# Reordering the hand-over from cross attention to a routed layer

## The diff under test

GpSimd holds the low part of the fourth piece until the last row scores exist. VectorE makes the low parts of the last mixed values and of block 0's rows before the second weight piece; it ranks the last batch before it adds its base rows; it changes the order of a bias and two low parts later. TensorE turns the first key of block 0 before the fourth projection. In the last quad of heads, ScalarE makes the high parts of the third quad's probabilities before the last third of the exponentials, VectorE inverts the second sums before their low parts, and TensorE turns these probabilities between two halves of an output product. No operation is added or removed, beside GpSimd's new wait.

```diff
--- before.py
+++ after.py
@@ -1006,6 +1006,8 @@
             split_low(1)
             split_low(2)
             out_stat(NB - 1)
+
+            pool.wait_ge(scored_row, NB)
             split_low(3)
             layer1_over(pool)
             gather_rows(1)
@@ -1327,8 +1329,9 @@
                     copy(hi[:, 2 * g:2 * g + 2, :].rearrange("p h t -> p (h t)"),
                          (f_O, f_T)[g][:]).then_inc(fo_hi_done, 1)
 
-            def score_exps(n):
-                for i, (heads, col) in enumerate(SCORE_TILES):
+            def score_exps(n, tiles=range(3)):
+                for i in tiles:
+                    heads, col = SCORE_TILES[i]
                     width = W // heads
                     tile_ = scores_of(n)[i]
                     act.wait_ge(f_maxed, 3 * n + i + 1)
@@ -1354,8 +1357,9 @@
                 if n == 0:
                     for j in range(NJ):
                         v_high_rows(PROJECTIONS.index(("v", 1)), j)
-            score_exps(FQ - 1)
+            score_exps(FQ - 1, range(0, 2))
             probs_high(FQ - 2)
+            score_exps(FQ - 1, range(2, 3))
             mixed_high(FQ - 2)
             split_high(split_early(FQ - 1))
             probs_high(FQ - 1)
@@ -1746,9 +1750,9 @@
                     hT_hi[:, i % NJ].rearrange("p c t -> p (c t)")).then_inc(hT_lo_done, 1)
 
             split_low(0)
-            split_low(1)
             o_low(STEPS - 1)
             h_low(0)
+            split_low(1)
             split_low(2)
             add_residual(NB - 1)
             x1_statistics(NB - 1)
@@ -1757,8 +1761,8 @@
             split_low(3)
             out_norm(NB - 1)
             row_scores(NB - 1)
+            rank(NB - 1, b_rank)
             base_rows(NB - 1)
-            rank(NB - 1, b_rank)
 
             def bias(r, u):
                 dve.wait_ge(f_projected, r + 1)
@@ -1823,17 +1827,17 @@
             rotate(0, 0, 0)
             add_rotated(0, 0, 0)
             take_rows(1, 0)
+            bias(2, bias_use(2, 0))
             fk_low(0, 0)
             value_low(1, 0)
-            bias(2, bias_use(2, 0))
             rotate(2, ROPED.index((2, 0)), 0)
             layer1_over(dve)
             weigh(1, h_sel[1][:], ln1_row[:])
             add_rotated(2, ROPED.index((2, 0)), 0)
             bias(3, bias_use(3, 0))
             h_low(1)
+            fk_low(1, 0)
             rotate(3, ROPED.index((3, 0)), 0)
-            fk_low(1, 0)
             add_rotated(3, ROPED.index((3, 0)), 0)
 
             take_rows(0, 1)
@@ -1928,8 +1932,8 @@
             mask_scores(FQ - 1, 1)
             mask_scores(FQ - 1, 2)
             invert(FQ - 1, 0)
+            invert(FQ - 1, 1)
             probs_low(FQ - 2)
-            invert(FQ - 1, 1)
             invert(FQ - 1, 2)
             mixed_low(FQ - 2)
             dve.wait_ge(f_rows_loaded, 32)
@@ -2235,8 +2239,8 @@
             pe.wait_ge(picks_made, NB)
             find_places(1)
             project_tile(2, 0, lambda: find_rows(1))
+            turn_fk(0, 0)
             project_tile(3, 0)
-            turn_fk(0, 0)
             turn_h(1)
             turn_fk(1, 0)
 
@@ -2358,8 +2362,9 @@
             turn_queries(FQ - 1)
             attend_out(FQ - 3, 0)
             score_quad(FQ - 1)
-            attend_out(FQ - 3, 1)
+            attend_out(FQ - 3, 1, range(0, 2))
             turn_probs(FQ - 2)
+            attend_out(FQ - 3, 1, range(2, QUAD))
             mix_quad(FQ - 2)
             turn_probs(FQ - 1)
             attend_out(FQ - 2, 0)
```

## The computation

```python
x = x + cross_attention(layernorm(x), ctx, mask, Wq, bq, Wk, bk, Wv, bv, Wo, qn_w, kn_w)
h = layernorm(x)
scores = einsum('btd,d->bt', h, w_router)
_, idx = top_k(scores, k)           # k = 16 of 128 rows in each batch
idx = sort(idx)
sel = h[b, idx].reshape(256, 512)   # pos = idx.reshape(256)
a = rms_norm(sel, ln1_w)
q = rope(a @ wq + bq); kk = rope(a @ wk + bk); v = a @ wv + bv
x1 = sel + softmax(causal(q @ kk.T / sqrt(128))) @ v @ wo
h2 = rms_norm(x1, ln2_w)
processed = x1 + silu(h2 @ w_gate) * (h2 @ w_up) @ w_down
g = sigmoid(scores[b, idx])
out = x + h.at[b, idx].set(g * processed + (1 - g) * sel)
```

## Where the time went without the edit

| what | before |
|---|---|
| time, median of 3 (lowest to highest) | 803.06 us (800.67 to 803.45) |
| the profiled execution: time, span | 804.6 us, 802.6 us |
| TensorE matmul busy | 751.9 us, 94% |
| VectorE busy | 601.7 us, 75% |
| GpSimd busy | 590.0 us, 74% |
| ScalarE busy | 530.8 us, 66% |
| mean granted TensorE clock | 0.989 of full speed |

### Profiler output for the unedited kernel

One profiled execution on the slowest core, in us unless ns is written; L12 is line 12 of the kernel. 1 busy time (PEld: TensorE's weight loads), 2 busy tenths in 40 slices (PEclk: granted clock), 3 DMA queues, 4 the chain that ended last, 5 costly groups with the idle time before them and its releaser, 6 DMA issues. The chain is left out here.

```text
span 802.6 us, 14053 instructions
## 1 busy us (share of the span) xinstructions
PE 751.9 (94%) x3672; PEld 623.9 (78%) x3672; DVE 601.7 (75%) x1051; ACT 530.8 (66%) x1854; POOL 590.0 (74%) x621
## 2 busy tenths in 40 slices
PE   5999989999999999999999999999776889989997
PEld 4888867788888888888888888888654678867885
DVE  4778757798898898898888889887777677854122
ACT  4454447888888888888888788878651355645440
POOL 2777665688888888888888888887863387657981
PEclk9999999999999999999999999999999799999999
DMA  8777753445545545545544554544565355322620
GB/s 255 216 225 216 232 175 106 102 97 133 136 104 136 137 108 128 137 114 124 134 121 121 131 130 113 136 116 109 133 244 177 121 180 174 117 101 102 205 77 27
DMA packets 125328, 113.35 MB, mean 141 GB/s; under 512 B 12336, under 2 KB 90544, under 8 KB 125168
## 3 DMA queue, kind: packets, MB, share of 16 engines
q1 hardware_dynamic: 124720, 111.13, 49.5%
q0 software_dynamic: 576, 1.84, 0.7%
HBM read 64.16 MB, written 17.30 MB: 101 GB/s over the span
## 5 line engine op out<-in xcount | busy, mean ns | idle before, releaser
L991 POOL TENSOR_TENSOR wp_lo<-raw,wp_hi 128x512 fp32r<-128x512 f32 x88 | 113.3, 1326 | 31.5 <-ACT wp_hi L1057 31.5
L1988 PE MATMUL b_y<-wo_hi,oT_hi 128*128 128x512 f32 x256 | 103.7, 405 | 10.4 <-DVE oT_lo L1394 10.4
L1162 ACT ACTIVATE p_row<-s_row,neg_max 128x128 f32<-128x128 f32 x256 | 100.0, 398 | 17.8 <-DVE neg_max L1509 17.5
L1990 PE MATMUL b_y<-wo_hi,oT_lo 128*128 128x512 f32 x256 | 101.3, 396 | 0.0
L1989 PE MATMUL b_y<-wo_lo,oT_hi 128*128 128x512 f32 x256 | 101.2, 395 | 0.0
L1988 PE MATMUL b_q<-wq_hi,xT_hi 128*128 128x512 f32 x244 | 96.1, 394 | 0.0
L1989 PE MATMUL b_q<-wq_lo,xT_hi 128*128 128x512 f32 x244 | 95.6, 392 | 0.0
L1990 PE MATMUL b_q<-wq_hi,xT_lo 128*128 128x512 f32 x244 | 95.4, 391 | 0.0
L949 POOL TENSOR_TENSOR pT_lo<-raw,pT_hi 128x512 fp32r<-128x512 f32 x60 | 78.4, 1306 | 15.6 <-ACT pT_hi L1057 15.4
L1169 ACT ACTIVATE p_row<-p_row,p_inv 128x128 f32<-128x128 f32 x248 | 78.8, 390 | 1.9 <-DVE p_inv L1524 1.9
L1077 ACT ACTIVATE sq_junk<-q_row 128x128 bf16<-128x128 f32 x256 | 75.2, 295 | 2.3 <-DVE q_row L1480 2.3
(11 more groups left out here) (379 smaller groups left out, 2306.9 us busy)
## 6 DMA issues: line engine op xcount, KB each, us to landing
raw<-raw SPq DMA_DIRECT2D x240, 64.0 KB, 2.2
raw<-q_nrm SPq DMA_DIRECT2D x120, 64.0 KB, 2.2
q_in<-q_nrm SPq DMA_DIRECT2D x120, 64.0 KB, 2.2
cx<-in_ctx_dram SPq DMA_DIRECT2D x16, 256.0 KB, 3.2
raw<-in_L_xattn_Wq_dram SPq DMA_DIRECT2D x16, 256.0 KB, 3.2
raw<-in_L_xattn_Wo_dram SPq DMA_DIRECT2D x16, 256.0 KB, 3.9
v_store<-v_out SPq DMA_DIRECT2D x16, 256.0 KB, 3.3
k_store<-k_tr SPq DMA_DIRECT2D x64, 64.0 KB, 2.1
```

Of the source, the lines that this page charges most:

```text
L991: last = pool.tensor_tensor(wp_lo[n % NSLOT][:, c, :], raw[RAW_OF[n]][:, c, :], wp_hi[n % NSLOT][:, c, :].bitcast(fp32), ALU.subtract)
L1162: e = act.activation(place, row, ACT.Exp, bias=neg_max[:, h:h + 1], accum_out=p_sum[:, h:h + 1])
L1988: pe.matmul(dst, left[0], right[0], start=start, stop=False)
L1990: return pe.matmul(dst, left[1], right[0], start=False, stop=stop)
```

## Timing with the edit

Faster: a run takes 0.82% less time than it did.

The changed kernel takes 795.83 us (median of 5, 793.88 to 796.12) against 803.06 us (median of 5, 799.43 to 803.45). The ratio is 0.9918, 95% interval 0.9891 to 0.9944, so 6.6 us of 803.06 with an interval of 4.5 to 8.8 us. The span of the profiled execution falls from 802.6 to 794.3 us.

A forecast was written before the change was run, and what follows sets the result against it. A serial chain at the layer hand-over, not TensorE as busiest engine, was taken to set the pace. 803.06 - 5.4 (hand-over) - 1.1 (probabilities' turn) = 796.6 us, range 793.8 to 800.6.

The forecast's parts named there:

- The front, 2.4 us: Ahead of the gather: holding GpSimd's fourth piece (1.8 us) and VectorE's early low parts (0.6 us) start the gather about 2.4 us earlier.
- the early low parts: Low part of mixed values ahead of second weight piece: spares TensorE up to 2 us, credited 0.6 us before the residual.
- the second part: Norm and score product: holding GpSimd's fourth piece ends its overlap with VectorE there, an estimated 1.8 us.
- Behind the gather, 3.0 us: First key, ready at 614.31 us but turned at 617.30 us behind a projection: turned first, it gives back about 3.0 us.
- TensorE's wait for these rows: TensorE's 4.8 us wait for the second block's normalised rows: the largest part of the 5.4 us hand-over gain.
- The rank ahead of the base rows: Last batch's rank put before adding the base rows: counted as nothing, since its scores need a turn first.
- An earlier gather alone would be lost: ScalarE copies the first key before squaring gathered rows, so an earlier gather without the earlier key turn gains nothing.
- The last quad, 1.1 us: Earlier turn of the probabilities takes about 1.1 us of TensorE's 2.2 us wait for their low parts.
- 5.4 us: Whole hand-over from attention layer to routed layer: gather about 2.4 us earlier plus about 3.0 us from the key's turn.
- The rival: Held piece, running with the rank, and later base-row store delay the gather about 4 us past its old time: 807 us; slower 0.04.

## Looking back

### Why the prediction came out as it did

**Main cause.** The hand-over from layer one to layer two is a serial chain through all engines, and the change shortens it at two places of about equal worth. In front of the gather: holding GpSimd's fourth piece until the scores exist, with VectorE's early low parts, took 3.5 us by itself (ratio 0.9956, interval 0.9941 to 0.9971). Behind the gather: turning the first key ahead of a projection, with VectorE's new order of bias and low parts, also took 3.5 us by itself (ratio 0.9957, interval 0.9938 to 0.9975). The reordered last quad shows 1.2 us in the trace and is within the noise by time. In the traces of the two kernels the second block's rows are turned 24.9 us after the rank of the batch before the last, where it was 28.7 us.

**The time.** 796.6 us were forecast and 795.83 us measured, within the range. The terms do not add up to this in the trace one by one: one in front and one behind came out smaller, and a gain that was not forecast filled the gap. That the total is so near is in part luck.

**The front, 2.4 us: near in sum, not in its parts.** The gather's issue moved from 18.93 to 16.59 us after that rank, 2.34 us. The residual came 1.4 us earlier, where the early low parts were credited with 0.6 us. The stretch from the residual to the scores fell by 1.1 us, where 1.8 us were forecast, since VectorE there now waits 1.20 us for the high part of a weight piece in place of 0.40 us. The mechanism of the second part is right: with GpSimd's wait alone the stretch fell by 1.9 us, the product from 1.63 to 0.69 us. The Trainium skill, "SBUF — State Buffer", section "SBUF: two separate sides", says that VectorE and GpSimd share a pair of ports that one of them locks for a whole instruction; the trace agrees in direction, as the product is slow only beside GpSimd's work and GpSimd's pair also takes 3.31 us there in place of 3.04 us. The early low parts alone measured 0.4 us with an interval from a gain of 1.6 to a loss of 0.9 us. The nearness of 2.34 us to the forecast is luck in one more way: in both traces TensorE stayed at its high clock in front of the gather, while two other traces with the old order there took 22.0 us, with matmuls 0.43 us apart. The forecast had no term for the clock.

**Behind the gather, 3.0 us: the mechanism was right, and this is the term that was mis-sized.** Made without the rest, the new order there (the key's earlier turn and VectorE's bias and low parts) shortened the stretch from the gather's issue to the rows' turn from 9.7 to 6.5 us, 3.2 us. In the whole change it fell only to 8.3 us, 1.4 us, because the gathered rows land 4.9 us after the issue in place of 3.6. TensorE's wait for these rows, which was to be most of the gain, fell only from 4.8 to 3.5 us. Moving the loads of two rows for later use away brought the landing back to 3.5 us and the stretch to 6.6 us. The forecast had no term for the landing. Putting the key's turn alone back behind the projection cost nothing that could be measured (ratio 0.9921, interval 0.9891 to 0.9950): in the trace of that kernel the gather started 2.1 us behind the loads, as TensorE ran slowly ahead of it, and the rows landed in 3.4 us.

**The rank ahead of the base rows, put at nothing, is where the landing was lost.** The rank began only 0.1 us earlier against the scores, since it waits for their turn, as forecast. But the base rows are then added 1.4 us later, so is their store, and the two loads that wait for this store are issued 4.1 us after the score product's end in place of 2.7 us. That puts them 0.7 us ahead of the gather in place of 1.9 us. An earlier front is not the reason: with GpSimd's wait alone the lead stayed at 2.0 us and the landing at 3.7 us. No run takes this one move back, so its cost in time is not shown.

**"An earlier gather alone would be lost" was wrong.** With GpSimd's wait alone, and the key still late, the stretch behind the gather's issue stayed at 9.8 us and the kernel became 2.5 us faster: the key's turn hangs on the same scores and moves with them.

**The last quad, 1.1 us: right in the trace.** The longest wait there fell from 2.2 to 0.9 us and the step behind it came 1.2 us earlier. By time alone the reordered last quad was not told apart from no change (ratio 0.9991, interval 0.9970 to 1.0012).

**What was not in the sum.** The two traces differ by another 3.9 us: 1.33 us of wait for a bias row, 1.5 us at low clock behind it, 1.05 us of fewer slow matmuls behind the rows' turn. These made up in the trace for what the hand-over fell short, 3.7 in place of 5.4 us. The bias wait is not the change's for certain: it was 0.3 us with the old hand-over and only the last quad reordered, none with GpSimd's wait alone, 1.22 us with only the order behind the gather changed, and 2.07 us with the whole change and the two loads moved. How much of it is in the medians stays open.

**The rival.** The forecast's way to slower was that the held piece and the later store of the base rows delay the gather. The store did come last (the gather's issue waited for it at the end), but the row numbers were ready only 0.1 us earlier (610.45 us, and 610.54 us for the store), and the held piece ran from 606.54 to 609.58 us, before them. The later store cost more by what it released beside the gather than by holding the gather up.

### What to carry to other kernels

A step that is put ahead of a store delays all that the store releases: here it moved two loads nearly onto the gather, whose landing went from 3.6 to 4.9 us, though the gather itself was held up by 0.1 us at most. Moving those loads away only helps if they don't land ahead of the next thing that is waited for. Moves on one serial chain are worth testing both alone and taken out: here the wait of GpSimd was worth 2.5 us alone and about 1 us, within the noise, in the whole; in the trace without it 3.9 us were lost in front of the gather and 1.8 us came back behind it. A short single trace of a kernel with chance waits of 1 to 3 us should be cut at a common step before its pieces are compared, and a piece should be read from more than one trace: the same order took 18.9 us in one and 22.0 us in two others.

### What the runs showed of the hardware beside this

TensorE's low clock came after a wait in some executions and not in others: after a 3.1 to 3.2 us wait ahead of the last output product in four of five traces, after waits of 1.9 to 2.4 us for the scores in four of seven, after 3.7 us in both. Matmuls of 512 columns then followed each other at 0.43 in place of 0.23 us. Single executions of the kernel before lay between 798.8 and 805.7 us.
